# The minimum ahead of the gate's logarithm issued on GpSimd in place of VectorE, in an eight-sequence language-model layer on one core

## The chip, the cores and the metric

The kernel runs on one core of a Trainium2 chip, in one launch. The metric is the device time of that core in microseconds (us): from the start of the execution to its end. A core has five engines that each run their own list of instructions in order: TensorE (PE in the profile, with its weight loads as PEld), VectorE (DVE), ScalarE (ACT), GpSimd (POOL) and the queue engine SyncE (SP), which here only starts transfers. Engines order their work among each other by semaphores alone. GpSimd starts transfers too, those with an index list.

## The reference, cut to what matters

Eight sequences of 1024 tokens go through an embedding with adapted rows, a recurrent mixing block with a gate, and a feed-forward block for the 128 best-scored tokens of each sequence.

```python
h = _L0_tok_ref(x, W, delta, token_indices)                       # W_adapted[x]
h = h + _L0_attn_ref(_layernorm(h), Wx, Wg, bg, Wo, A, Dp)
h = h + _L0_ffn_ref(_layernorm(h), Wr, br, W1, b1, W2, b2)
# in _L0_attn_ref
gate = jax.nn.sigmoid(x @ Wg + bg)
delta = softplus(delta_bias[..., :, None] + B_ssm[..., None, :])
hst = exp(d_t * A) * hst + d_t * d_t                              # 32 heads x 128 states, 1024 steps
y_full = (y[..., None] + xg * Dp).reshape(b, l, dm) * gate
return y_full @ Wo
```

The gate is computed with the same function table as the rest: z = x Wg + bg, then e = exp(-z), then gate = exp(-ln(1 + e)). Before the logarithm, e is cut to 2^62 by a minimum. That minimum is what the change is about.

## The kernel before

**Passes.** The work is one software pipeline over the sequences. In pass b the kernel does three things at once: the part called pre for sequence b+1 (gather the rows, normalise, project, gate), the recurrence for sequence b (ssm), and the part called post for sequence b-1 (gate the result, multiply with Wo, normalise again), with the feed-forward block (ffn) of sequence b-2. Pass -1 has only pre. Passes 0 to 6 have pre and ssm, passes 1 to 8 post, passes 2 to 9 ffn. Each pass is 32 steps h = 0 to 31, one per head of the recurrence. A sequence has eight tiles of 128 tokens, t = 0 to 7; tile t of pre begins at step 1 + 3t (`pre_step`), tile t of post at step 6 + 3t (`post_step`).

**Order.** There is no scheduler. Each engine's program is a Python function `one(b, ...)` that walks over the 32 steps and writes out, in a fixed order, what falls due in each. An engine that meets a semaphore that is not yet there stops, with all that stands behind it.

**A head's step.** TensorE makes ps_z (line 606), ScalarE exponentiates it into u (472), takes the logarithm (481), squares (426) and exponentiates with A (431), VectorE runs the scan over 1024 time steps in `states` (880), and TensorE contracts four heads' states with C (617), of which VectorE picks the diagonal blocks and sums them (905, 910).

**Pre of tile t.** GpSimd gathers rows of W into emb (351) and lays adapted rows over them (358), two tiles at a time. VectorE takes the statistics (951, 954), ScalarE makes rstd (537, 539), VectorE makes xn (960). TensorE transposes it into ps_x (636), ScalarE makes xt_hi (492), VectorE xt_lo (924), TensorE projects into ps_p and ps_t (587). GpSimd multiplies xn by the skip weights (376, step 2 + 3t) and SyncE stores it as `skip` (292). ScalarE makes gate = exp(-ps_t) (521, step 4 + 3t), the minimum follows (967 before the change, VectorE, step 5 + 3t), then ScalarE's logarithm and exponential (546, 548, step 6 + 3t), and SyncE stores the gate (295). The tile `gate` has two buffers, by t mod 2.

**Post of tile t.** SyncE loads q_xd and q_gate (306, 307), GpSimd adds y (386) and multiplies the two (390, step 4 + 3t), TensorE transposes the product into ps_b (658), ScalarE makes yt_hi (499), VectorE yt_lo (931), TensorE multiplies with Wo, VectorE adds into q_h (975), normalises (977, 979, 984) and takes the router's dot product (990). GpSimd adds the normalised row into q_h (394, step 11 + 3t), and SyncE stores it (318) and, after that, loads the q_h of tile t + 2 (311) and then the q_xd of tile t + 3.

**Ffn.** VectorE ranks the tokens in steps 2 to 8 (lines 839 to 845), GpSimd gathers the chosen rows into fx in step 11 (402), TensorE runs the two products in steps 13 to 28, GpSimd adds the result to the output (408).

**The flag.** In step 26 VectorE looks for inputs that would overflow (1003, 1005), and at a pass's end every engine branches on the result. The two branches hold the same steps, so a program's list shows the recurrence's passes twice; one of them runs.

## Time and profile before

| | |
|---|---|
| Time, median of 3 runs | 1770.01 us (1766.45 to 1773.93) |
| The profiled execution: its own time | 1770.37 us |
| The profiled execution: span, first to last instruction | 1768.6 us |
| TensorE matmul busy | 1339.9 us, 76% of the span |
| VectorE busy | 1400.9 us, 79% |
| ScalarE busy | 1351.4 us, 76% |
| GpSimd busy | 640.3 us, 36% |
| Mean granted TensorE clock | 0.857 |

Three engines are busy for three quarters of the span, none for all of it. The chain that ended last divides accordingly: VectorE 32%, TensorE 29%, ScalarE 22%, issue 12%. So the share of one engine over the whole tells little, and the page has to be read by stretch of a pass. 1.8 us of the execution's own time lie outside the span.

### The profile page before, as it was taken

To read this page: it belongs to the slowest core of one execution; us is meant where nothing else is said; L and a number is where in the kernel's file an instruction comes from. 1 tells how busy PE (TensorE), PEld (TensorE's weight loads), DVE (VectorE), ACT (ScalarE), POOL (GpSimd) and SP (SyncE) were. 2 spreads that over 40 slices of the span, in tenths; PEclk is the share of its full clock that TensorE was granted. 3 is DMA by queue.
4 is the path that set the end of the run, shared out by engine and by line. 5 is a ranking of instruction groups with operands and counts; after the bars stand their busy time and mean duration, and the time that the engine had idled before them with its cause. 6 is when DMAs were issued, how large, how long until landed. Compare 5 with 4: busy or idle time off the path is not lost.

```text
span 1768.6 us, 25561 instructions
## 1 busy us (share of the span) xinstructions
PE 1339.9 (76%) x9282; PEld 932.7 (53%) x9282; DVE 1400.9 (79%) x2022; ACT 1351.4 (76%) x1921; POOL 640.3 (36%) x427
## 2 busy tenths in 40 slices
PE   1867758775798778896898778896898648847736
PEld 0645536553576446763676356753576336526424
DVE  6347778998997889888987989788987898794340
ACT  0479999998789878998799888997799869941201
POOL 3433115452343353444343543345433123222210
PEclk9988868997799978997799888997899768868958
DMA  3432113433245443654254433644265304443624
GB/s 121 131 97 72 43 43 114 141 122 134 82 131 175 153 139 100 199 158 136 78 183 159 161 125 96 197 155 138 67 214 159 116 30 150 161 131 125 203 83 137
DMA packets 140673, 228.06 MB, mean 129 GB/s; under 512 B 18240, under 2 KB 51520, under 8 KB 140516
## 3 DMA queue, kind: packets, MB, share of 16 engines
q1 hardware_dynamic: 128436, 205.02, 35.5%
q0 software_dynamic: 12080, 21.15, 4.6%
q8 instruction: 74, 1.21, 0.3%
q14 instruction: 83, 0.68, 0.1%
HBM read 156.74 MB, written 86.11 MB: 137 GB/s over the span
## 4 chain that ended last, share of the span: by engine, by line
DVE 32%; PE 29%; ACT 22%; issue 12%; DMA 3%; POOL 1%; SPq 0%; DVEq 0%; POOLq 0%; ACTq 0%
DVE states L880 12%; PE ps_t L587 5%; ACT u L472 5%; ACT u L431 5%; PE ps_b L587 4%; ACT states L426 4%; PE ps_f L723 3%; PE ps_p L587 3%; PE ps_z L606 3%; DVE one_hot L842 3%; PE ps_y L617 2%; DVE one_hot L839 2%; DVE picked L905 2%; PE ps_f L730 2%; ACT u L481 2%
## 5 line engine op out<-in xcount | busy, mean ns | idle before, releaser
L880 DVE TENSOR_TENSOR_SCAN states<-u,states 128x1024 f32<-128x1024 f32 x256 | 623.4, 2435 | 28.5 <-ACT u L431 28.3
L606 PE MATMUL ps_z<-db_parts,head_sel 64*128 64x512 f32 x512 | 145.2, 563 | 200.5 <-ACT u L472 168.2
L431 ACT ACTIVATE u<-u,a_t 128x1024 f32<-128x1024 f32 x256 | 293.3, 1146 | 0.3
L472 ACT ACTIVATE u<-ps_z 128x1024 f32<-128x1024 f32 x256 | 260.3, 1017 | 40.2 <-PE ps_z L606 40.0
L386 POOL TENSOR_TENSOR q_xd<-q_xd,y 128x512 f32<-128x512 f32 x64 | 101.2, 1581 | 491.5 <-DMA q_xd<-skip 454.9
L481 ACT ACTIVATE u<-u 128x1024 f32<-128x1024 f32 x256 | 270.1, 1055 | 0.3
L426 ACT ACTIVATE states<-u 128x1024 f32<-128x1024 f32 x256 | 270.3, 1056 | 0.0
L606 PEld LDWEIGHTS ps_z<-db_parts,head_sel 64*128 64x128 f32 x512 | 53.5, 206 | 294.9 <-ACT u L472 217.5
L617 PE MATMUL ps_y<-states,b_and_c 128*32 128x128 f32 x4096 | 166.8, 313 | 43.4 <-DVE picked L905 30.5
L376 POOL TENSOR_TENSOR xn<-xn,dp_row 128x512 f32<-128x512 f32 x64 | 97.0, 1515 | 253.1 <-PE ps_x L636 252.7
L617 PEld LDWEIGHTS ps_y<-states,b_and_c 128*32 128x32 f32 x4096 | 124.7, 124 | 90.5 <-issue 65.8
L394 POOL TENSOR_TENSOR q_h<-q_h,x 128x512 f32<-128x512 f32 x64 | 109.6, 1712 | 155.2 <-DVE x L984 155.2
L924 DVE TENSOR_TENSOR xt_lo<-ps_x,xt_hi 128x512 fp32r<-128x512 f32 x64 | 44.1, 689 | 113.2 <-ACT xt_hi L492 112.9
L730 PE MATMUL ps_f<-ffn_w,hid 128*128 128x512 f32 x256 | 128.1, 631 | 4.5 <-ACT hid L564 4.5
L723 PE MATMUL ps_f<-fxt,ffn_w 128*128 128x128 f32 x1024 | 124.0, 281 | 4.8 <-ACT hid L528 4.0
L723 PEld LDWEIGHTS ps_f<-fxt,ffn_w 128*128 128x128 f32 x1024 | 121.6, 197 | 8.6 <-issue 7.2
L587 PE MATMUL ps_b<-wo_hi,yt_hi 128*128 128x512 f32 x256 | 115.0, 449 | 9.7 <-DVE yt_lo L931 9.7
L358 POOL DMA_INDIRECT emb<-adapted,row_i x64 | 86.1, 1345 | 97.4 <-DMA emb<-W,id_i 86.0
L390 POOL TENSOR_TENSOR q_gate<-q_gate,q_xd 128x512 f32<-128x512 f32 x64 | 115.0, 1797 | 12.6 <-DMA q_gate<-gates 4.3
L587 PE MATMUL ps_t<-wg_hi,xt_hi 128*128 128x512 f32 x256 | 118.6, 463 | 0.0
L499 ACT ACTIVATE yt_hi<-ps_b 128x512 fp32r<-128x512 f32 x64 | 38.0, 594 | 99.0 <-PE ps_b L658 98.9
L587 PE MATMUL ps_t<-wg_hi,xt_lo 128*128 128x512 f32 x256 | 111.1, 434 | 0.0
(167 smaller groups left out, 2873.6 us busy)
## 6 DMA issues: line engine op xcount, KB each, us to landing
ffn_w<-W SPq DMA_DIRECT2D x128, 512.0 KB, 5.0
embedded<-emb SPq DMA_DIRECT2D x64, 256.0 KB, 3.6
skip<-xn SPq DMA_DIRECT2D x64, 256.0 KB, 3.1
gates<-gate SPq DMA_DIRECT2D x64, 256.0 KB
q_xd<-skip SPq DMA_DIRECT2D x64, 256.0 KB, 3.7
q_gate<-gates SPq DMA_DIRECT2D x64, 256.0 KB, 4.5
q_h<-embedded SPq DMA_DIRECT2D x64, 256.0 KB, 2.8
normed<-x SPq DMA_DIRECT2D x64, 256.0 KB, 4.3
```

The costliest lines, as they stand in the source:

```text
L390: pool.tensor_tensor(q_gate[:, t % 2, :], q_gate[:, t % 2, :], q_xd[:, 0, :], ALU.mult).then_inc(s_yf, 1)
L394: pool.tensor_tensor(q_h[:, t % 2, :], q_h[:, t % 2, :], x2[:, t % 2, :], ALU.add).then_inc(s_base, 1)
L426: act.activation(x[:, h // GROUP % 2, h % GROUP, :], u[:, i % RING, :], ACT.Square).then_inc(s_xa, 1)
L431: act.activation(u[:, i % RING, :], u[:, i % RING, :], ACT.Exp, scale=a_t[:, h:h + 1]).then_inc(s_a, 1)
L472: act.activation(now, z, ACT.Exp).then_inc(s_zr, 1)
L481: act.activation(now, now, ACT.Ln, bias=1.0).then_inc(s_d, 1)
L587: last = pe.matmul(psum, lhs[:, k, :], rhs[:, k, :], start=(k == 0 and j == 0), stop=(k == KC - 1 and j == 2 and not more))
L606: pe.matmul(ps_z[:, half, :], head_sel[low:low + 2 * H, h:h + 1].broadcast_to([2 * H, P]), db_parts[low:low + 2 * H, :], start=False, stop ...
L617: last = pe.matmul(ps_y[BLK * q:BLK * q + BLK, P * j:P * j + P], cs[c % 2][:, BLK * k:BLK * k + BLK], x[:, g % 2, :, BLK * k:BLK * k + BLK ...
L723: last = pe.matmul(ps_f[:, col:col + P], w[:, k, P * f:P * f + P], fxt[:, k, :], start=(k == 0), stop=(k == KC - 1))
L730: last = pe.matmul(ps_f[:, :], hid[:, f, :], w[:, j, :], start=(f == 0), stop=(f == FT - 1))
L880: dve.tensor_tensor_scan(s, u[:, i % RING, :], s, 0.0, ALU.mult, ALU.add).then_inc(s_scan, 1)
```

## The change

The minimum on `gate` is taken out of VectorE's program and put into GpSimd's. It stays in the same step (5 + 3t), waits for the same semaphore (s_ge, ScalarE's exponential at 521) and raises the same one (s_gm, for which ScalarE's logarithm at 546 waits). Nothing else changes.

```diff
@@ GpSimd, in one(), if pre: for t in range(TILES)
                             if h == pre_step(t) + 1:
                                 wait(pool, s_pt, n + 1)
                                 pool.tensor_tensor(xn[:, t % 2, :], xn[:, t % 2, :], dp_row[:, :], ALU.mult).then_inc(s_xd, 1)
+                            if h == pre_step(t) + 4:
+                                wait(pool, s_ge, n + 1)
+                                pool.tensor_scalar(gate[:, t % 2, :], gate[:, t % 2, :], BIG, None, ALU.min).then_inc(s_gm, 1)
@@ VectorE, in one()
-                    if pre:
-                        for t in range(TILES):
-                            n = TILES * (b + 1) + t
-                            if h == pre_step(t) + 4:
-                                wait(dve, s_ge, n + 1)
-                                dve.tensor_scalar(gate[:, t % 2, :], gate[:, t % 2, :], BIG, None, ALU.min).then_inc(s_gm, 1)
```

In GpSimd's list the first place to look at is pass -1, tiles 4 to 7 of pre, and the first rows of pass 0 (names in square brackets are semaphores: pre_t is TensorE's transpose of xn, gate_exp ScalarE's exponential of the gate, rows_even the landed gather). Before:

```order
L376 TENSOR_TENSOR xn<-xn,dp_row 128x512 [waits pre_t] x4
L351 DMA emb<-W,id_i 128x512 [waits xn_ready,rows_spilled_even]
L351 DMA emb<-W,id_i 128x512
L358 DMA emb<-adapted,row_i 128x512 [waits rows_even]
L358 DMA emb<-adapted,row_i 128x512
```

The change, from the same four multiplications on:

```order
L376 TENSOR_TENSOR xn<-xn,dp_row 128x512 [waits pre_t]
L379 TENSOR_SCALAR gate<-gate 128x512 [waits gate_exp]
L376 TENSOR_TENSOR xn<-xn,dp_row 128x512 [waits pre_t]
L351 DMA emb<-W,id_i 128x512 [waits xn_ready,rows_spilled_even]
L351 DMA emb<-W,id_i 128x512
L379 TENSOR_SCALAR gate<-gate 128x512 [waits gate_exp]
L358 DMA emb<-adapted,row_i 128x512 [waits rows_even]
L358 DMA emb<-adapted,row_i 128x512
```

Between two multiplications of xn there now stands a wait for ScalarE, and the two overlays that belong to the next sequence's first tiles stand behind the minimum of tile 7.

The second place is GpSimd in a pass with post, tiles 3 and 4 (x2_ready is VectorE's normalised row, post_load_odd the landed q_gate). Before:

```order
L390 TENSOR_TENSOR q_gate<-q_gate,q_xd 128x512 [waits y_gated,post_load_odd]
L358 DMA emb<-adapted,row_i 128x512 [waits rows_odd]
L358 DMA emb<-adapted,row_i 128x512
L376 TENSOR_TENSOR xn<-xn,dp_row 128x512 [waits pre_t]
L394 TENSOR_TENSOR q_h<-q_h,x 128x512 [waits x2_ready]
L386 TENSOR_TENSOR q_xd<-q_xd,y 128x512 [waits y_ready,post_load_xg]
```

The change:

```order
L393 TENSOR_TENSOR q_gate<-q_gate,q_xd 128x512 [waits y_gated,post_load_odd]
L358 DMA emb<-adapted,row_i 128x512 [waits rows_odd]
L358 DMA emb<-adapted,row_i 128x512
L379 TENSOR_SCALAR gate<-gate 128x512 [waits gate_exp]
L376 TENSOR_TENSOR xn<-xn,dp_row 128x512 [waits pre_t]
L397 TENSOR_TENSOR q_h<-q_h,x 128x512 [waits x2_ready]
L389 TENSOR_TENSOR q_xd<-q_xd,y 128x512 [waits y_ready,post_load_xg]
```

The minimum stands behind a product that waits for a transfer, and ahead of the multiplication of xn and of the addition into q_h, both of which SyncE waits for.

## Rows read from the trace of the kernel before

**Rows 1.** Page, part 1: busy us (share of the span) and instructions by engine.
```profile
PE 1339.9 (76%) x9282; PEld 932.7 (53%) x9282; DVE 1400.9 (79%) x2022; ACT 1351.4 (76%) x1921; POOL 640.3 (36%) x427
```
**Rows 2.** Windows of pass 4: us; busy PE, PEld, DVE, ACT, POOL; clock, DMA share, GB/s.
```profile
816.00:868.00 52.00, 37.58 (x248) 24.90 (x248) 46.55 (x86) 43.23 (x57) 23.40 (x17) 0.79 0.40 127
868.00:928.00 60.00, 59.31 (x450) 46.75 (x450) 53.43 (x81) 50.21 (x79) 23.68 (x17) 0.89 0.43 137
976.00:1010.00 34.00, 24.00 (x190) 13.42 (x188) 32.83 (x40) 30.32 (x40) 16.73 (x10) 0.92 0.35 121
```
**Rows 3.** Tile gate: ns min/median/max, first and last start us, form.
```profile
L967 DVE TENSOR_SCALAR gate<-gate x64: 393/416/1450, 51.8 to 1368.9; 128x512 f32<-128x512 f32 x64
```
**Rows 4.** Chain that ended last: start us, us; first and last of 13 such pieces.
```profile
299.89 1.34 DVE gate L967
...
1368.87 1.22 DVE gate L967
```
**Rows 5.** Scans (page, part 5; tile states), then timelines of POOL and DVE at 906.
```profile
L880 DVE TENSOR_TENSOR_SCAN states<-u,states 128x1024 f32<-128x1024 f32 x256 | 623.4, 2435 | 28.5 <-ACT u L431 28.3
```
```profile
L880 DVE TENSOR_TENSOR_SCAN states<-u,states x256: 2256/2281/4168, 116.9 to 1569.5; 128x1024 f32<-128x1024 f32 x128
```
```profile
906.00 1.30 POOL L376 TENSOR_TENSOR xn<-xn,dp_row 128x512 f32<-128x512 f32 x1
906.87 3.82 DVE L880 TENSOR_TENSOR_SCAN states<-u,states 128x1024 f32<-128x1024 f32 x1
907.24 1.29 POOL L394 TENSOR_TENSOR q_h<-q_h,x 128x512 f32<-128x512 f32 x1
```
**Rows 6.** Timelines of pass -1: start us, us, engine line; in brackets the idle time before.
```profile
49.19 1.27 POOL L376 TENSOR_TENSOR xn<-xn,dp_row 128x512 f32<-128x512 f32 x1 [2.79 <-PE ps_x L636]
...
58.60 1.24 POOL L358 DMA_INDIRECT emb<-adapted,row_i  x1 [0.30 <-issue]
...
101.45 1.01 POOL L358 DMA_INDIRECT emb<-adapted,row_i  x1 [0.30 <-issue]
```
```profile
50.16 0.58 ACT L521 ACTIVATE gate<-ps_t 128x512 f32<-128x512 f32 x1
...
60.19 0.63 ACT L546 ACTIVATE gate<-gate 128x512 f32<-128x512 f32 x1
...
63.68 0.60 ACT L492 ACTIVATE xt_hi<-ps_x 128x512 fp32r<-128x512 f32 x1 [2.20 <-PE ps_x L636]
```
```profile
101.42 0.49 DVE L967 TENSOR_SCALAR gate<-gate 128x512 f32<-128x512 f32 x1 [6.37 <-ACT gate L521]
...
104.37 1.26 DVE L951 BATCH_NORM_STATS2 stats<-emb 128x6 f32<-128x512 f32 x2
```
**Rows 7.** Timelines of DVE and ACT at the end of pass 4.
```profile
978.63 1.45 DVE L967 TENSOR_SCALAR gate<-gate 128x512 f32<-128x512 f32 x1
...
992.73 2.88 DVE L880 TENSOR_TENSOR_SCAN states<-u,states 128x1024 f32<-128x1024 f32 x1
```
```profile
991.09 1.14 ACT L431 ACTIVATE u<-u,a_t 128x1024 f32<-128x1024 f32 x1
```
**Rows 8.** Timelines of DVE and ACT early in pass 4, tile 0.
```profile
848.23 0.30 ACT L537 ACTIVATE rstd<-mv,small 128x2 f32<-128x2 f32 x1 [5.78 <-DVE mv L954]
```
```profile
858.96 0.69 DVE L924 TENSOR_TENSOR xt_lo<-ps_x,xt_hi 128x512 fp32r<-128x512 f32 x1
```
**Rows 9.** Timelines of POOL, ACT and PE in pass 2, tiles 0 and 3.
```profile
493.40 3.32 POOL L394 TENSOR_TENSOR q_h<-q_h,x 128x512 f32<-128x512 f32 x1
...
513.50 1.28 POOL L390 TENSOR_TENSOR q_gate<-q_gate,q_xd 128x512 f32<-128x512 f32 x1
...
516.26 1.02 POOL L358 DMA_INDIRECT emb<-adapted,row_i  x1 [0.31 <-issue]
```
```profile
519.84 0.66 ACT L546 ACTIVATE gate<-gate 128x512 f32<-128x512 f32 x1
```
```profile
517.03 0.65 PE L658 MATMUL ps_b<-ident,q_gate 128*128 128x128 f32 x4
```

## The prediction, made before the changed kernel ran

> **What bounds the kernel now.** I read the page's busy shares first: three engines at 76 to 79% and GpSimd at 36% [rows 1]. The reader is to see that no engine is the bound over the whole, and that GpSimd has time, but that this says nothing on when. So next come windows cut at the places where the chain of waits changes engine, in one full pass [rows 2]. From 816 to 868 us (router) VectorE is busy 46.6 of 52 us and from 976 to 1010 us (the pass's last steps) 32.8 of 34 us: it paces there. From 868 to 928 us TensorE is busy 59.3 of 60 us: VectorE's time is worth nothing there. The clock of TensorE is 0.79, 0.89 and 0.92 in the three. Of a pass of 193 us VectorE thus paces about 86 us, and of the eight minimums of a pass three fall into them (tiles 0, 1 and 7).
>
> Then the instruction itself. The minimum takes VectorE 0.39 us at least, 0.42 in the median, but up to 1.45 [rows 3]. The chain of waits holds it 13 times among the longer pieces, 9.8 us in all, from 299.89 to 1368.87 us [rows 4]. That sum is the most that taking it away can return on the chain as it stands.
>
> The long ones show the resource on which the change turns. GpSimd and VectorE exclude each other for some operations. At 906 us two GpSimd operations run back to back, 906.00 to 908.53, and the scan that starts at 906.87 takes 3.82 us in place of 2.28 [rows 5]: it waits until GpSimd is through. In the other direction GpSimd's addition at 493.40 takes 3.32 us [rows 9], where an undisturbed product takes 1.27 [rows 6]: a scan was on its way. And the minimum at 978.63 takes 1.45 us [rows 7], since a GpSimd product has to end first. Over 256 scans the mean is 2.435 and the median 2.281 us, so 0.154 x 256 = 39 us of waiting lie in the scans today [rows 5].
>
> **What is removed.** 64 minimums leave VectorE. On the chain:
> Tile 7 of passes 2, 3, 4 and 6 has the long form (1.22 to 1.45 us). In pass 4 VectorE then works without a pause to 1010 us, so all behind it could move up by 1.45. What is late next is ScalarE: the scan at 992.73 needs the operation that begins at 991.09 and ends near 992.2 [rows 7], which allows 0.5 us; the same scan now takes 2.88 us because a GpSimd addition is in the way, and an earlier start of that addition may give back up to 0.6 more. I take 1.0 us, between 0.5 and 1.45, for each of the four: -4.0. Passes 1 and 5 have the short form, 0.4 each, of which I take 0.3: -0.6.
> Tile 0 of passes 2 to 6 is on the printed chain with about 0.35 us, yet I count nothing. ScalarE starts at 848.23 on what VectorE had finished before the minimum, works through, and hands over xt_hi just before VectorE starts xt_lo at 858.96 [rows 8]: ScalarE holds that date whatever VectorE saves.
> Pass 1, tile 1, 1.34 us [rows 4]: the pass is mostly ScalarE's, I take 0.9: -0.9.
> Sum removed: -5.5 us (bounds -2.8 for 0.5 us at each of the four tile-7 places with 0.8 for the rest, and -9.8).
>
> **What is added.** GpSimd gets 64 operations on 128 x 512 fp32 with one input. No row shows one of that size. The lower bound is VectorE's 0.39 us for the same work [rows 3], the upper the two-input product of the same size, 1.27 us undisturbed [rows 6]; I take 0.8, in the middle, since one operand in place of two has to be read. The Trainium skill, GPSIMD Engine Reference, section on engine selection, says that operations with one input run at roughly line rate there; an estimate from that page's 1.2 GHz is 512 / 1.2 = 0.43 us, and by it the fills below would be some 0.4 us shorter each and the total near 1770. No run so far shows it.
>
> *Pass -1.* TensorE, ScalarE and VectorE hand each other one tile every 7.3 us, and GpSimd has to follow. Today it multiplies xn for tile 1 at 49.19, before ScalarE's exponential for tile 0 ends at 50.74 (50.16 + 0.58) [rows 6]; now it waits for it, runs the minimum to 51.6 and starts the multiplication 2.5 us later. The gathers and overlays behind it move by the same, so that the pair that ends at 59.84 [rows 6] ends at 62.3. The minimum of tile 1 stands behind it and ends at 63.1. ScalarE's logarithm, today at 60.19, and its exponential then end near 64.5, and xt_hi, on the chain at 63.68 [rows 6], waits: +0.9. Tile 3 repeats it with less: +0.5. Tile 7: VectorE's minimum starts at 101.42, as soon as the exponential is there; GpSimd is then in its overlay pair and ends it at 102.46 (101.45 + 1.01); the statistics, which wait for what it brings, follow at 104.37 and are on the chain to pass 0 [rows 6]. In the change the pair (two of 1.01 us and a gap of 0.3) begins only after the exponential and the minimum, at 102.3, and ends at 104.6: +2.2. Sum: +3.6 us, with 0.39 us +2.3, with 1.27 us +5.
>
> *The port, in the VectorE-paced stretches.* 18 minimums (three in each of passes 1 to 6) can stop a scan. The 256 GpSimd products of today cost the scans 39 us, 0.15 each, and the minimums, xn and x a like amount per product; 0.3 x 0.8 / 1.5 = 0.16 us each, some of which is slack: +2.0 (0 to +5).
>
> *ScalarE's wait.* The logarithm now waits for GpSimd. Mostly ScalarE comes long after the exponential, and GpSimd is there first. The tight place is tile 3. In pass 2 GpSimd is through its overlays at 517.28 (516.26 + 1.02) and the logarithm starts at 519.84, 2.6 us later [rows 9]; pass 5 reads the same, the others more. What delays GpSimd there is tile 2: the wait for the exponential and for a scan, the minimum and xn now stand ahead of the addition that today is done at 496.72 (493.40 + 3.32) [rows 9]. That scan ends near 495.6; minimum 0.8, xn and addition 1.27 each give 498.9, 2.2 us later, and SyncE hands that on. Then 2.2 + 0.8 against 2.6 is 0.4 us late in two passes, in TensorE's stretch, where ScalarE has idle time (50.2 of 60 us busy [rows 2]): +0.5 (0 to +3).
>
> **Sum.** -5.5 + 3.6 + 2.0 + 0.5 = +0.6 us. The profiled execution took 1770.4 us (span 1768.6 and 1.8 around it) and is 0.4 above the median. So 1771.0 us.
>
> **The rivals.**
> *Slower: GpSimd becomes late for TensorE.* In pass 2 TensorE transposes q_gate of tile 3 at 517.03; the product is done at 514.78 (513.50 + 1.28) [rows 9]: 2.2 us. The loop is: addition into q_h, store, load of q_h, store of skip, load of q_xd, sum, product, minimum, xn, addition. The 2.2 us above just fill the gap, and each further minimum in the loop adds 0.8. If one more scan falls between (2.3 us [rows 5]), TensorE waits in the stretch that it paces: 5 passes x 2.3 = +11.5, so 1782.5. It decides from a delay of 2.2 us in GpSimd's product on. Against it: part of the delay is absorbed where SyncE holds q_xd back for other reasons, and only tile 3 is that tight.
> *Slower: the port alone.* If each of the 48 minimums of passes 1 to 6 stopped VectorE for 0.33 us, and half of it counted, that is +8 in place of +2.0: 1771.0 + 6 = 1777. The Trainium skill, GPSIMD Engine Reference, introduction, calls GpSimd the wrong choice for ordinary elementwise arithmetic; this rival is what that rule would come to here.
> *Faster: the whole of the chain's minimums comes back.* -9.8 with the scans' waits unchanged and pass -1 at +1 gives 1770.4 - 8.8 = 1761.6; with fewer meetings between the engines it may be under 1761. For it: the long minimums are all caused by meetings. Against it: the same GpSimd product would then meet another operation.
> *The change does not do what it says:* that can't be; the list of instructions shows it.
>
> **How the numbers follow.** Forecast 0.60; late for TensorE 0.17; the port 0.12; all comes back 0.11. The range reaches from between the forecast's low end (1771.0 - 4.3 - 2.0 = about 1764.7) and the fast rival to the slower one: 1763 to 1782. A measurement of this kernel tells 0.5% (8.9 us) from no change; faster than that (under 1761.1) is 0.09, slower (over 1778.9) 0.19, between 0.72.
>
> **What would show it.** In the profile after: a GpSimd minimum of 0.8 us undisturbed; the statistics that stood at 104.37 near 107 to 108; ScalarE waiting for the minimum only in pass -1 and at tile 3; VectorE's busy time less by 43.6 us (64 minimums of 0.68 us mean) plus what the scans lose; TensorE's wait for q_gate unchanged. I am wrong if the GpSimd operation takes over 1.3 us, if TensorE waits for q_gate in passes 2 to 6, or if the scans' mean rises by more than 0.05 us.

## The result, and the profile after

| | before | after |
|---|---|---|
| median of the runs, us | 1770.01 (1766.45 to 1773.93) | 1795.02 (1790.34 to 1808.15) |
| ratio, with its 95% interval | | 1.015 [1.0106, 1.0194] |
| profiled execution, us | 1770.4 (span 1768.6) | 1808.15 (span 1806.4) |
| VectorE busy, us | 1400.9 | 1376.9 |

The kernel became slower, by 25 us in the median. The forecast was 1771.0, and 1795 lies outside its range of 1763 to 1782. The profiled execution of after is the slowest of its five, so its own distances are larger than the median's: 38 us more than before in the trace against 25 in the runs. It is read here for the kind of thing that happens; the sizes are taken from the ratios of the experiments. The change was also run a second time, beside later experiments ("the change, repeated": 1.0134 [1.0099, 1.017], its trace 18 us longer than before).

The busy shares of the changed kernel, and under them the shares of the chain of waits by engine:

```profile
PE 1353.8 (75%) x9282; PEld 946.8 (52%) x9282; DVE 1376.9 (76%) x1958; ACT 1351.4 (75%) x1921; POOL 787.4 (44%) x491
...
issue 20%; POOL 17%; ACT 16%; PE 16%; DVE 15%; DMA 13%; SPq 1%; POOLq 0%; ACTq 0%; DVEq 0%
```

The chain before read DVE 32%, PE 29%, ACT 22%, issue 12%, DMA 3%, POOL 1%. GpSimd went from 1 to 17%, transfers from 3 to 13%, "issue" from 12 to 20%, and VectorE lost half of its share. GpSimd is busy only 44% of the span and is nevertheless in the path. VectorE has 64 instructions fewer, yet its busy time fell by 24 us only, where the removed minimums had held 43.6. The mean granted clock of TensorE is 0.845 here and was 0.857 before, with 13.9 us more of matmul time; in the repeated execution it is 0.853, with 10.2 us less of matmul time than before, and that one is 18 us longer all the same. So the clock is not what makes the change slower, though it may have a part in the distance between its two traces (pass 1 below ran at 0.85 in the first and 0.89 in the second).

Now the groups of instructions: the moved minimum (busy us in total, mean ns of one, idle before them and what ended it), then with lowest/median/highest ns, and the scans.

```profile
L379 POOL TENSOR_SCALAR gate<-gate 128x512 f32<-128x512 f32 x64 | 151.4, 2365 | 210.4 <-ACT gate L524 209.9
...
L883 DVE TENSOR_TENSOR_SCAN states<-u,states 128x1024 f32<-128x1024 f32 x256 | 625.0, 2442 | 33.7 <-ACT u L434 33.2
```

```profile
L379 POOL TENSOR_SCALAR gate<-gate x64: 1481/2644/3574, 50.8 to 1407.9; 128x512 f32<-128x512 f32 x64
```

The shortest of the 64 takes 1.481 us, where VectorE's took 0.39 [rows 3], and more than the two-input product of the same size on the same engine, 1.27 [rows 6]. The median is 2.644 us: in this execution most are not undisturbed. In the repeated one the median is 1.523 and the mean 2.124 us, after 2.365 here, so how many meet a scan differs from run to run. The scans, on the other hand, have hardly moved: mean 2.442 after 2.435 [rows 5]. One VectorE group did get longer, the operation that writes xn: 47.1 us in total after 38.4. Where the two engines meet, it is now mostly GpSimd that waits.

The waits of the change (us in total, times, longest):

```profile
POOL gate L379 <- ACT gate L524: 209.9, 33, 15.5
...
ACT gate L549 <- POOL gate L379: 29.5, 10, 6.0
...
PE ps_b L661 <- POOL q_gate L393: 23.7, 9, 4.7
```

```profile
SPq L292 <- POOL xn L376: 363.8, 34, 25.5
SPq L318 <- POOL q_h L397: 313.9, 53, 15.9
```

The same before:

```profile
PE ps_b L658 <- POOL q_gate L390: 12.0, 4, 4.6
```

```profile
SPq L292 <- POOL xn L376: 238.6, 34, 25.3
SPq L318 <- POOL q_h L394: 158.0, 45, 7.1
```

And TensorE's wait in the repeated execution of the change:

```profile
PE ps_b L661 <- POOL q_gate L393: 11.5, 4, 5.3
```

Before, TensorE waited 12.0 us in 4 waits for q_gate and its weight loads 14.4 in 5, all of it in the last passes, which have no pre; now it is 23.7 in 9 and 27.8 in 11, of which 8.6 in 4 matmul waits lie in pass 1 and 3.2 in one in pass 3. But the repeated execution of the same kernel has 11.5 us in 4 waits, all in the last passes as before: TensorE's waits for q_gate do not go with the loss. ScalarE's logarithm waits ten times for the minimum, 29.5 us. SyncE, which stores q_h and the skip product and then loads for the next tile, waited 158.0 us for q_h and 238.6 for xn, and now 313.9 and 363.8 (296.2 and 363.0 in the repeated execution).

**The loop in the path.** This is a piece of the chain of waits in pass 2 (start, length, what):

```profile
576.13 1.26 POOL xn L376
577.39 3.21 POOL q_h L397
...
580.62 2.03 DMA out<-q_h
...
582.71 0.32 SPq L311
...
583.07 1.38 SPq L292
...
584.62 2.66 DMA q_xd<-skip
...
587.35 1.79 POOL q_xd L389
...
589.27 1.28 POOL q_gate L393
...
593.18 3.57 POOL gate L379
596.76 1.26 POOL xn L376
598.02 3.23 POOL q_h L397
```

From one addition into q_h (577.39) to the next (598.02) it takes 20.6 us, and the chain never leaves GpSimd, SyncE and the transfers. Each "..." is the little ones between (issue, and the semaphore wait of L196) and, at 590.56, 2.58 us of issue. The minimum at 593.18 takes 3.57 us, and the skip product and the addition stand behind it. In the trace this round is the chain for most of passes 1 and 2 (from 282 to 625 us) and parts of pass 3; before, GpSimd was 1% of the chain. In the repeated execution it is 17% again, and transfers 14%. That the chain runs through this round does not price it, however. Before, the same two additions of pass 2 lie 17.0 us apart (551.40 and 568.36) and the next 22.8 behind them (591.12); in the change it is 20.6 and 20.0, so over both rounds 40.6 against 39.7.

Where the 38 us of this execution lie is seen by cutting at the first exponential of the recurrence in each pass on ScalarE. "Place late" and "fast version" are experiments below; every column is one profiled execution, in us:

| pass | before | the change | the change, repeated | place late | fast version |
|---|---|---|---|---|---|
| -1 | 109.8 | 119.3 | 118.5 | 119.7 | 109.6 |
| 0 | 151.9 | 152.1 | 151.9 | 151.9 | 151.9 |
| 1 | 164.0 | 172.5 | 166.1 | 162.9 | 162.6 |
| 2 | 195.3 | 201.1 | 194.1 | 201.8 | 197.1 |
| 3 | 194.2 | 201.7 | 198.8 | 200.3 | 192.8 |
| 4 | 197.2 | 197.1 | 194.6 | 200.7 | 194.5 |
| 5 | 195.1 | 200.9 | 201.0 | 198.8 | 194.5 |
| 6 | 193.0 | 193.1 | 192.6 | 200.4 | 192.7 |
| rest | 368.2 | 368.7 | 369.1 | 365.7 | 368.2 |

Pass -1 costs 8.7 to 9.9 us each time it holds the moved minimums. Passes 1 to 6 together are 27.6 us longer in the first trace of the change and 8.4 in the second, and most of that comes in steps of 4 to 8 us, in passes that are not the same ones from one execution to the next. In passes 2 to 6 the steps go with one wait, that of ScalarE's logarithm for the minimum of tile 3. Where it is 3.9 to 4.2 us (passes 2, 3 and 5 of the first execution, 3 and 5 of the second), the pass is 4.6 to 7.5 us longer than before; where it is 0.4 to 1.8 us (4 and 6; 2, 4 and 6), the pass is not longer (-2.6 to +0.1). With the place late it is 4.1 to 6.4 us in all five, and all five passes are 3.5 to 7.4 us longer; in the fast version there is no such wait and none of the five is more than 1.8 us longer. What decides is a start by tenths of a microsecond: in the five long cases of the change a scan began 0.07 to 0.52 us ahead of the minimum, while in pass 4 the minimum began 0.08 and 0.09 us ahead of the scan and took 1.5 us. Pass 2 of the second execution, whose counterpart in the first is shown below under "Tile 3 of pass 2":

```profile
528.67 0.63 ACT L549 ACTIVATE gate<-gate 128x512 f32<-128x512 f32 x1 [0.39 <-POOL gate L379]
```

**Pass -1.** The first exponential of pass 0 on ScalarE marks its end. Before, in a timeline of ScalarE, whose last field is the idle time ahead and its releaser:

```profile
109.78 1.02 ACT L472 ACTIVATE u<-ps_z 128x1024 f32<-128x1024 f32 x1 [2.84 <-PE ps_z L606]
```

After, in the timeline of all engines, what stands on the way there:

```profile
50.77 1.51 POOL L379 TENSOR_SCALAR gate<-gate 128x512 f32<-128x512 f32 x1 [4.92 <-ACT gate L524]
52.26 1.29 POOL L376 TENSOR_TENSOR xn<-xn,dp_row 128x512 f32<-128x512 f32 x1
...
62.75 1.53 POOL L379 TENSOR_SCALAR gate<-gate 128x512 f32<-128x512 f32 x1
...
64.31 0.63 ACT L549 ACTIVATE gate<-gate 128x512 f32<-128x512 f32 x1 [4.09 <-POOL gate L379]
...
65.50 0.58 ACT L495 ACTIVATE xt_hi<-ps_x 128x512 fp32r<-128x512 f32 x1
...
102.83 1.07 POOL L351 DMA_INDIRECT emb<-W,id_i  x1
...
109.74 1.09 POOL L358 DMA_INDIRECT emb<-adapted,row_i  x1 [1.53 <-DMA emb<-W,id_i]
...
113.37 1.29 DVE L954 BATCH_NORM_STATS2 stats<-emb 128x6 f32<-128x512 f32 x2 [4.53 <-DMA emb<-adapted,row_i]
...
119.33 1.02 ACT L475 ACTIVATE u<-ps_z 128x1024 f32<-128x1024 f32 x1 [3.37 <-issue]
```

119.33 against 109.78: 9.55 us lost before the first scan. xn of tile 1 moved from 49.19 [rows 6] to 52.26, ScalarE waits 4.09 us for tile 1's minimum, which puts the next xt_hi at 65.50 in place of 63.68 [rows 6], and the gather, 94.18 before and 102.83 now, brings the statistics from 104.37 [rows 6] to 113.37.

**Tile 3 of pass 2.** The timeline of the changed kernel, all engines:

```profile
535.26 0.66 PE L661 MATMUL ps_b<-ident,q_gate 128*128 128x128 f32 x4
...
537.75 0.46 ACT L509 ACTIVATE proj<-ps_p 128x320 f32<-128x320 f32 x1
...
538.52 2.41 DVE L883 TENSOR_TENSOR_SCAN states<-u,states 128x1024 f32<-128x1024 f32 x1
...
538.84 3.37 POOL L379 TENSOR_SCALAR gate<-gate 128x512 f32<-128x512 f32 x1
...
542.25 0.63 ACT L549 ACTIVATE gate<-gate 128x512 f32<-128x512 f32 x1 [4.04 <-POOL gate L379]
```

A scan begins 0.3 us ahead of the minimum, which then takes 3.37 us. ScalarE, through with proj at 538.2, stands still for 4.04 us. TensorE takes q_gate at 535.26, 0.75 us after the product ended at 534.51; it had 2.2 us before [rows 9]. The Trainium skill, SBUF — State Buffer, section "SBUF: two separate sides", describes the two engines' shared access as an exclusive lock, taken for the whole instruction by whichever of the two starts first while the other waits; by that rule the minimum here is the scan's 2.41 us and then 1.48 us of work, and the trace agrees (538.52 + 2.41 + 1.48 = 542.41, and it ends at 538.84 + 3.37 = 542.21).

### The profile page after: what moved, and what is told of

Same layout as the page of the kernel before. It is cut to its first block, busy times and chain, and to the rows that moved or that the text cites. A ratio compares the mean times of both kernels' runs of the same rounds, so it can differ in the third digit from the quotient of the medians.

```text
span 1806.4 us, 25561 instructions
## 1 busy us (share of the span) xinstructions
PE 1353.8 (75%) x9282; PEld 946.8 (52%) x9282; DVE 1376.9 (76%) x1958; ACT 1351.4 (75%) x1921; POOL 787.4 (44%) x491
## 4 chain that ended last, share of the span: by engine, by line
issue 20%; POOL 17%; ACT 16%; PE 16%; DVE 15%; DMA 13%; SPq 1%; POOLq 0%; ACTq 0%; DVEq 0%
DVE states L883 6%; DMA q_xd<-skip 5%; ACT u L475 4%; POOL gate L379 3%; ACT u L434 3%; PE ps_b L590 3%; DMA emb<-W,id_i 3%; ACT states L429 3%; POOL emb L358 3%; DMA out<-q_h 3%; POOL q_xd L389 2%; POOL xn L376 2%; POOL q_h L397 2%; PE ps_t L590 2%; POOL q_gate L393 2%
## 5 line engine op out<-in xcount | busy, mean ns | idle before, releaser
L389 POOL TENSOR_TENSOR q_xd<-q_xd,y 128x512 f32<-128x512 f32 x64 | 91.3, 1427 | 425.5 <-DMA q_xd<-skip 388.6
L379 POOL TENSOR_SCALAR gate<-gate 128x512 f32<-128x512 f32 x64 | 151.4, 2365 | 210.4 <-ACT gate L524 209.9
L358 POOL DMA_INDIRECT emb<-adapted,row_i x64 | 93.3, 1457 | 83.9 <-DMA emb<-W,id_i 70.5
L590 PE MATMUL ps_p<-wx_hi,xt_hi 128*128 128x320 f32 x256 | 99.0, 387 | 20.3 <-DVE xt_lo L927 20.3
```

The costliest lines, as they stand in the source:

```text
L358: pool.indirect_dma_start(emb[:, t % 4, :], None, adapted_dram, bass.IndirectOffsetOnAxis(row_i[:, TILES * b + t:TILES * b + t + 1], 0), b ...
L379: pool.tensor_scalar(gate[:, t % 2, :], gate[:, t % 2, :], BIG, None, ALU.min).then_inc(s_gm, 1)
L590: last = pe.matmul(psum, lhs[:, k, :], rhs[:, k, :], start=(k == 0 and j == 0), stop=(k == KC - 1 and j == 2 and not more))
```

## The experiments

The theory after the result: the operation costs little by its amount and much by the place where it falls. It puts a wait and 1.5 to 3.5 us in front of GpSimd's skip product, additions and gathers, on which SyncE, TensorE and ScalarE wait. How much of it holds is told at the end of this part. The rivals: the shared access slows VectorE's scans; the amount of GpSimd work is what counts; it is pass -1 alone, or tile 3 alone. Ratios are to the kernel before on the same chip. The first four edits are against the kernel before, the others against the change; where GpSimd leaves a minimum out, VectorE makes it in its old place.

### The wait and the operation apart

The wait alone on GpSimd; the minimum stays on VectorE:

```diff
+                            if h == pre_step(t) + 4:
+                                wait(pool, s_ge, n + 1)
```

> The kernel before, with the minimum on VectorE as it was; GpSimd only waits for the gate's exponential at the place where the change puts the minimum. Theory L (loop): the chain after the change runs through GpSimd and SyncE (addition into q_h, store, load, q_xd, sum, product, minimum, xn), and it is late because the 1.48 to 3.5 us of the minimum stand in it behind the wait; the wait alone delays xn of the next tile but adds no work: 1771 to 1778 us. Rival W (wait): the blocked GpSimd queue is the whole cost: 1790 to 1800. Rival P (port): the cost is VectorE's scans held up by GpSimd: 1770, nothing.

Measured: 1773.94 us, 1.0052 [1.0035, 1.0069]. Pass -1 is 3.1 us longer, and the skip product takes its time instead, since it now starts when the exponential is done and a scan is under way: mean 2.101 us, against 1.515 before (SyncE's wait for it grows from 238.6 to 325.1 us in total). But VectorE pays too, in a way that the change cannot have: its own minimum and GpSimd's skip product are now released by the same exponential. The minimum's median grows from 0.416 to 1.220 us, its total from 43.6 to 58.6.

Then the operation alone, on a buffer that nobody reads, without a wait for the gate:

```diff
+        spare = sb("spare", [P, 2, DM])
...
+                                wait(pool, s_spare, n)
+                                pool.tensor_scalar(spare[:, t % 2, :], spare[:, t % 2, :], BIG, None, ALU.min).then_inc(s_spare, 1)
```

> The kernel before, with the minimum on VectorE as it was; GpSimd in addition runs a minimum of the same size on a tile of its own at the place of the change, without a wait for ScalarE. Theory L: each of the 64 lengthens GpSimd's part of the loop by 1.5 us or more, but it can start earlier, in time that GpSimd has free: 1775 to 1788 us, product to TensorE's transpose closer than before at tile 3. Rival W: 1770. Rival P: all of the change's cost and more, since VectorE keeps its own minimum: 1795 to 1805, with the scans' mean over 2.50 us.

Measured: 1779.7 us, 1.0068 [1.0043, 1.0092]. Here the scans' mean is 2.475 us, 0.04 above before; of the other runs only the one that leaves pass -1 to VectorE has as much (2.476).

Both, with VectorE still making the true minimum, so that ScalarE never waits for GpSimd:

```diff
+                                wait(pool, s_ge, n + 1)
+                                wait(pool, s_spare, n)
+                                pool.tensor_scalar(spare[:, t % 2, :], spare[:, t % 2, :], BIG, None, ALU.min).then_inc(s_spare, 1)
```

> The kernel before, with the minimum on VectorE as it was; GpSimd waits for the gate's exponential and then runs a minimum of the same size on a tile of its own. ScalarE does not wait for GpSimd. Theory L: what costs is GpSimd's lateness for TensorE and SyncE, so nearly all of the change's 25 us are here: 1790 to 1805. Rival A (ScalarE's wait for GpSimd at the logarithm, in pass -1 and at tile 3, is what costs): 1772 to 1780 here.

Measured: 1790.4 us, 1.0123 [1.0098, 1.0149]. The chain of this kernel has the loop in it, with about half of GpSimd's share in the change, and SyncE waits as long as there, without any wait of ScalarE for the minimum:

```profile
DVE 23%; PE 21%; ACT 19%; issue 17%; DMA 10%; POOL 9%; SPq 1%; POOLq 0%; DVEq 0%; ACTq 0%
```

```profile
PE ps_b L665 <- POOL q_gate L397: 18.5, 8, 4.2
```

```profile
SPq L294 <- POOL xn L379: 364.6, 34, 25.3
SPq L320 <- POOL q_h L401: 316.5, 55, 14.4
```

Wait 0.52% and operation 0.68% add up to 1.20%, and both together measure 1.23%. The change has 1.34% and 1.5% in its two measurements, and the intervals overlap: a loss of nearly this size is there without any wait of ScalarE for the minimum. How much of it is also in the change is not settled by it. These three kernels keep VectorE's own minimums, and here too they are held up (51.5 us in total after 43.6), a cost that the change does not have.

### What the removal is worth

The minimum left out altogether, so that ScalarE waits for the exponential only:

```diff
-                                wait(act, s_gm, n + 1)
+                                wait(act, s_ge, n + 1)
...
-                                dve.tensor_scalar(gate[:, t % 2, :], gate[:, t % 2, :], BIG, None, ALU.min).then_inc(s_gm, 1)
```

> The kernel before without any minimum: ScalarE's logarithm waits for its exponential alone. It shows what the 64 operations on VectorE are worth. By the prediction's sum for what is removed: 1764 to 1766 us (5.5 us less, at most 9.8 less). A rival in which VectorE's saved 43.6 us come back in proportion to its share of the chain (32%) gives 14 us less, 1756.

Measured: 1765.39 us, 0.9978 [0.9963, 0.9993], or -3.9 us (0.22% of 1768). That is what taking 64 minimums off VectorE gives when nothing is added elsewhere, of 43.6 us of busy time.

One part of it, tile 7, tried by itself, against the change: GpSimd makes the minimum of tile 7 in passes 1 to 6, VectorE all the others.

```diff
+                            if b >= 1 and t == 7 and h == pre_step(t) + 4:
```

> GpSimd makes the minimum of tile 7 in passes 1 to 6 only, VectorE all others. The prediction's step: 1.0 us gained in four passes and 0.3 in two: 1763 to 1766 us, 4.6 us less than before. Rival: what follows on VectorE is held by GpSimd's additions just as the minimum was, and the gain is under 2 us: 1766 to 1769.

Measured: 1769.39 us, 1.0005 [0.9985, 1.0025]. Nothing of the 4.6 us counted for these six places comes back. The measurement holds what is removed and what is added in one. The timeline of pass 4, VectorE and GpSimd:

```profile
983.26 1.53 POOL L379 TENSOR_SCALAR gate<-gate 128x512 f32<-128x512 f32 x1
...
984.75 1.29 POOL L397 TENSOR_TENSOR q_h<-q_h,x 128x512 f32<-128x512 f32 x1
985.15 3.04 DVE L883 TENSOR_TENSOR_SCAN states<-u,states 128x1024 f32<-128x1024 f32 x1
```

The scan at 985.15 takes 3.04 us, 0.76 more than the median, behind two GpSimd operations that follow each other.

### The length of the operation

Half the columns of the tile; the other half goes uncut into the logarithm:

```diff
-                                pool.tensor_scalar(gate[:, t % 2, :], gate[:, t % 2, :], BIG, None, ALU.min).then_inc(s_gm, 1)
+                                pool.tensor_scalar(gate[:, t % 2, 0:256], gate[:, t % 2, 0:256], BIG, None, ALU.min).then_inc(s_gm, 1)
```

> The change with the minimum on GpSimd over 256 of the 512 columns; the other half of the gate is not cut. Place and wait are those of the change. Theory L2: the operation takes 0.8 to 0.9 us undisturbed in place of 1.48, 0.65 less in each turn of the loop and in each tile of pass -1: 1780 to 1786. If the wait and the order alone were the cost: 1793 to 1796.

Lowest, median and highest ns of the half-width form:

```profile
L379 POOL TENSOR_SCALAR gate<-gate x64: 835/885/2917, 51.4 to 1385.6; 128x256 f32<-128x256 f32 x64
```

0.835 against 1.481 us: 0.646 us for 256 columns, 2.5 ns each, and 0.19 us that do not depend on the width. The time: 1793.08 us, 1.0146 [1.0094, 1.0198]. The mean of the operation fell to 1.60 us, from 2.37 and 2.12 in the two executions of the change. Pass -1 is 1.8 to 2.6 us shorter in its trace (116.7 us), and yet no saving can be measured, in an interval of one per cent. The expectation of 1780 to 1786 us failed, and the one for the wait and the order alone (1793 to 1796) holds by the median; the interval allows both.

### The place in the step

The same 64 minimums, moved to the end of GpSimd's step, behind sum, product, skip product and the addition:

```diff
-                            if h == pre_step(t) + 4:
-                                wait(pool, s_ge, n + 1)
-                                pool.tensor_scalar(gate[:, t % 2, :], gate[:, t % 2, :], BIG, None, ALU.min).then_inc(s_gm, 1)
...
+                    if pre:
+                        for t in range(TILES):
+                            n = TILES * (b + 1) + t
+                            if h == pre_step(t) + 4:
+                                wait(pool, s_ge, n + 1)
+                                pool.tensor_scalar(gate[:, t % 2, :], gate[:, t % 2, :], BIG, None, ALU.min).then_inc(s_gm, 1)
```

> The change with GpSimd's minimum at the end of its step: behind the multiplication of xn and the addition into q_h in place of ahead of them. GpSimd does the same work and ScalarE waits for it. Theory L2 (wait and length add up because they stand ahead of what SyncE and TensorE wait for): xn and q_h go out without the exponential, so most of the 25 us go: 1773 to 1782 us, with ScalarE's wait for the minimum larger at tile 3. Rival (GpSimd has too much work, wherever it stands): 1790 to 1797. Rival A (ScalarE's wait at the logarithm is what costs): more than the change, over 1795.

Measured: 1805.12 us, 1.0203 [1.0161, 1.0246], slower still, where 1773 to 1782 was expected. Its waits, of ScalarE and TensorE and then of SyncE:

```profile
ACT gate L552 <- POOL gate L400: 32.9, 8, 6.4
...
PE ps_b L664 <- POOL q_gate L390: 11.8, 4, 5.7
```

```profile
SPq L292 <- POOL xn L376: 250.5, 33, 25.2
SPq L318 <- POOL q_h L394: 167.0, 44, 8.6
```

TensorE's wait for q_gate and both waits of SyncE are back near the values of before, and GpSimd's share of the chain falls from 17 to 6%. The loop is mostly gone, yet the loss is not: what is left of it goes by way of ScalarE, which was the rival's condition for a time over 1795. GpSimd and ScalarE at tile 3 of pass 2:

```profile
527.26 1.30 POOL L376 TENSOR_TENSOR xn<-xn,dp_row 128x512 f32<-128x512 f32 x1
528.52 1.30 POOL L394 TENSOR_TENSOR q_h<-q_h,x 128x512 f32<-128x512 f32 x1
529.77 3.50 POOL L400 TENSOR_SCALAR gate<-gate 128x512 f32<-128x512 f32 x1
...
533.31 0.63 ACT L552 ACTIVATE gate<-gate 128x512 f32<-128x512 f32 x1 [4.88 <-POOL gate L400]
```

The next kernel takes pass -1 out of the change, which keeps its place in the step:

```diff
-                            if h == pre_step(t) + 4:
+                            if b >= 0 and h == pre_step(t) + 4:
```

> The change in passes 0 to 6 alone; in pass -1 VectorE keeps the minimum. In the profile pass -1 became 9.5 us longer (109.5 to 119.0 us up to the first exponential of the recurrence). If that is a cost of its own: 9.5 us less than the change, 1783 to 1788. If it is slack that later passes take back: 1793 to 1796.

Measured: 1804.37 us, 1.0186 [1.0141, 1.0231]. Leaving pass -1 as it was saves nothing, though the change had lost 9.55 us in it. In the trace pass -1 is back at 110.8 us, but passes 1 to 6 are 32 us longer than before. Neither of the two times named beforehand came. The same exception with the late place (the block as above, behind the additions):

```diff
+                            if b >= 0 and h == pre_step(t) + 4:
```

> late_in_step with pass -1 given back to VectorE, tile 3 left on GpSimd. If the two costs of late_in_step add up, pass -1 is 10 us of it and tile 3 the rest: 1792 to 1797 us, and the difference to late_not_tile3 is 25 us for five waits and what they move. If pass -1's delay is taken back later: 1802 to 1806.

Measured: 1799.71 us, 1.0181 [1.0153, 1.0208], with 24.3 us of waiting by ScalarE for the minimum in five waits, the longest 4.9 us: tile 3 in passes 2 to 6. The time lies between the two that were expected.

### Tile 3

First the late place, with VectorE keeping pass -1 and tile 3 of passes 2 to 6; GpSimd has the other 51 minimums:

```diff
+                            if b >= 0 and not (b >= 2 and t == 3) and h == pre_step(t) + 4:
```

> late_in_step with two places given back to VectorE: pass -1 and tile 3 of passes 2 to 6. GpSimd keeps 51 of 64 minimums. Theory T3: the cost of late_in_step is ScalarE's wait at tile 3 (4.9 us in pass 2's trace, five passes) and pass -1 (9.9 us); without them 1764 to 1772 us. Rival (amount of GpSimd work, or port): still over 1785.

Measured: 1765.34 us, **0.9977 [0.9967, 0.9988]**. It is faster than both kernels of this case. Its minimums on GpSimd (lowest, median and highest ns):

```profile
L400 POOL TENSOR_SCALAR gate<-gate x51: 1474/1661/3476, 129.3 to 1367.7; 128x512 f32<-128x512 f32 x51
```

GpSimd is busy 768.5 us, 19 less than in the change, and ScalarE waits nowhere for a GpSimd minimum. With 51 of 64 operations on GpSimd the kernel gains 0.23%, as much as with no minimum at all. So the amount of work is not the cost. The kernel before this one (1.0181) differs from it by five minimums alone, those of tile 3, and was run beside it on the same chip: behind GpSimd's other work they cost 2.0%, some 36 us for 24.3 us of waits of ScalarE. This is the clearest cost in the case.

The order of the change, with tile 3 given back:

```diff
-                            if h == pre_step(t) + 4:
+                            if not (b >= 2 and t == 3) and h == pre_step(t) + 4:
```

> The change (minimum ahead of xn and of the addition into q_h) with tile 3 of passes 2 to 6 given back to VectorE. The loop through SyncE keeps the wait and the other minimums, pass -1 its 9.5 us. Theory T3 with both ends: tile 3 is where the loop is tight for TensorE and for ScalarE alike, so most of passes 2 to 6 comes back, while pass -1 and pass 1 (8.5 us longer in the profile) stay: 1778 to 1788 us. Rival: the loop alone, whatever tile: 1790 to 1796.

Measured: 1788.54 us, 1.0093 [1.0062, 1.0124]. ScalarE's waits fall from 29.5 us in ten to 11.4 in five, and nine tenths of a per cent are left. In its trace 10.1 us of that lie in pass -1 (119.9 us), and passes 1 to 6 together are 8.3 us longer than before, as in the repeated execution of the change (8.4); its interval overlaps that of the repeated change too. So in this order the return of tile 3 is not shown to save anything.

The reverse, tile 3 of passes 2 to 6 alone on GpSimd:

```diff
-                            if h == pre_step(t) + 4:
+                            if b >= 2 and t == 3 and h == pre_step(t) + 4:
```

> The change's order, but GpSimd makes the minimum of tile 3 in passes 2 to 6 only (5 of 64); VectorE makes the other 59. If tile 3 is a cost by itself, 5 minimums cost 5 x 2 to 5 us: 1778 to 1792. If it is late only because the minimums of tiles 0 to 2 have already made GpSimd late (the 2.2 us of the prediction's step): 1766 to 1773.

Measured: 1767.05 us, 1.0007 [0.9996, 1.0017].

```profile
517.90 1.54 POOL L379 TENSOR_SCALAR gate<-gate 128x512 f32<-128x512 f32 x1
...
519.48 0.64 ACT L549 ACTIVATE gate<-gate 128x512 f32<-128x512 f32 x1 [0.44 <-POOL gate L379]
```

Alone, tile 3 makes ScalarE wait 0.44 us and costs nothing that can be measured. It becomes 4 to 5 us late only in kernels where GpSimd makes the minimums of the earlier tiles too, and then when a scan begins just ahead of it.

And the change once more, beside these:

> The change itself once more, beside the next three on the same chip: 1790 to 1800 us, ratio about 1.015, if chips and executions agree. Over 1800 would say that the 25 us depend on the execution, and that first_pass_kept (1.019) can't be set against the 1.015 of another chip.

Measured: 1791.26 us, 1.0134 [1.0099, 1.017], in line with the first 1.015.

### Pass -1

The late place, tile 3 of passes 2 to 6 on VectorE, and pass -1 on GpSimd: it differs from the fast version by the eight minimums of pass -1 alone. The two were run on different chips, each against the kernel before on its own.

```diff
+                            if not (b >= 2 and t == 3) and h == pre_step(t) + 4:
```

> late_not_tile3 with pass -1 on GpSimd again: GpSimd makes 59 of 64 minimums, VectorE tile 3 of passes 2 to 6. The difference to late_not_tile3 (0.9977) prices pass -1 alone. Its trace length says 9.9 us: 1773 to 1777, ratio 1.003 to 1.004. If later passes take it back, as first_pass_kept seemed to say: 1764 to 1768.

Measured: 1778.1 us, 1.007 [1.005, 1.009], against 0.9977. Eight operations cost 0.93% of the time by the ratios (16 us), and 12.9 us by the spans of the two profiled executions (1776.7 and 1763.8). The first exponential of pass 0 stands at 119.41 us in it and at 109.56 in the fast version, so 9.85 us are in pass -1 itself; pass 5 is 3.5 us longer (198.0 after 194.5 us), and that is the rest.

### What the place in the step is worth

Three pairs of kernels leave the same minimums to GpSimd and differ only in the place, in front of or behind the other work of the step:

| on GpSimd | in front | behind |
|---|---|---|
| all 64 | 1.015 [1.0106, 1.0194] and 1.0134 [1.0099, 1.017] | 1.0203 [1.0161, 1.0246] |
| 56, without pass -1 | 1.0186 [1.0141, 1.0231] | 1.0181 [1.0153, 1.0208] |
| 59, without tile 3 of passes 2 to 6 | 1.0093 [1.0062, 1.0124] | 1.007 [1.005, 1.009] |

In none of them is the place behind shown to be faster, and with all 64 it looks slower. So the theory holds in part: the amount of work is not the cost, and behind the other work it is two groups of minimums that cost, tile 3 and pass -1: with both given back 1.0203 becomes 0.9977. That the loop through SyncE costs something by itself, beyond being what the chain is made of, is not shown. The fast version's counterpart, 51 minimums in front, was not run.

## Why the prediction missed, step by step

The two steps that failed most are the fills of pass -1, +3.6 us in the sum and 9.55 and 8.67 in the two traces, and what was added in passes 1 to 6, +2.5 us against -5.5 for what is removed, so -3.0 together: the traces have +27.6 and +8.4 there.

- **"I take 0.8", the length of the operation: wrong.** It takes 1.48 us, above both ends of the bounds (0.39 and 1.27). The two-input product was not an upper bound for a one-input operation. The Trainium skill, GPSIMD Engine Reference, engine selection, has one-input operations at roughly line rate, which made an estimate of 0.43 us; the trace disagrees by a factor of 3.4, and the measurement decides.
- **"Pass -1 ... Sum: +3.6": the mechanism right, the size wrong.** The three places named are those in the trace. Tile 1 was to delay xt_hi by 0.9 us and did so by 1.8; after tile 3 the delay is 3.7 where 1.4 was counted, before tile 7's minimum it is 5.25, and the statistics, expected near 107 to 108, stand at 113.37, 9.0 late. The steps used 0.8 us for the minimum, and took each tile's delay by itself, where each gather starts behind all the waits and minimums before it. It came to +9.55 in the trace, and on top of the fast version to 13 to 16 us with what follows.
- **"ScalarE's wait ... +0.5 (0 to +3)": place right, size wrong.** In passes 2 to 6 the wait at tile 3 is 4.04, 3.91, 1.80, 4.10 and 0.40 us in the first execution, and 0.39, 4.22, 1.78, 4.20 and 0.39 in the second, where the working had 0.4 in two passes. The long ones have a scan ahead of the minimum, and the passes that hold them are 4.6 to 7.5 us longer. The working let a scan delay tile 2 but not the tile 3 minimum itself. With tile 3 alone on GpSimd the wait is 0.44 us; the agreement with 0.4 is chance, since the working for that case would be 0.8 us in a gap of 2.6 and no wait.
- **"GpSimd becomes late for TensorE", given 0.17, at 1782.5: this rival had the path, but not what it does to TensorE.** Its loop is the chain after, from the addition over store, loads, sum, product and minimum back to the addition. The text said that it decides from a delay of 2.2 us; an operation of 1.48 us behind a scan alone is 3.4, so it was decided by the number above. Its effect did not come: TensorE's waits for q_gate in passes 2 to 6 are one of 3.2 us, in pass 3, and 8.6 us in pass 1, which the rival did not name, and in the repeated execution there are none at all before the last passes. Wait and operation, with ScalarE's part taken out, cost 1.23%, with some of it on VectorE's own minimum; the late place takes the loop out of the waits and saves nothing. What the loop costs by itself stays open.
- **"-4.0 and -0.6 for tile 7": wrong.** Tile 7 alone measures 1.0005 [0.9985, 1.0025]. In pass 4 VectorE's saving is given back to the next scan, behind two GpSimd operations in a row; the prediction allowed up to 0.6 us for that and still took 1.0 of 1.45. The whole removal is worth 3.9 us in place of 5.5, so that total was near, but the six places that made up most of it do not show it. (The interval of 0.9978 allows 1.2 to 6.5 us.)
- **"The port ... +2.0": about right for VectorE.** The scans' mean rose by 0.007 us and not by 0.05, so the rival of 1777 is out. But the same meetings have another side, GpSimd's: its operation has a mean of 2.37 and 2.12 us in the two executions, after 1.48 undisturbed.
- **"VectorE busy time less by 43.6 us": wrong**, 24.0. The other VectorE work grew by 19.6 us in that execution; the scans account for 1.6 of it and xn for 8.7. The kernel without any minimum reads 1377.1 us as well, so the smaller fall is not due to the work added on GpSimd.
- **Right:** the removal is worth little (0.22% for 43.6 us of work), the first sign of trouble is in pass -1 and at tile 3, and VectorE's scans don't lose. Tile 0 counted at nothing was not tried by itself.

**What stays open.** The costs do not add up, and neither the loop's own cost nor the place's is shown. In the order of the change, leaving pass -1 on VectorE did not save its 9.55 us (1.0186 [1.0141, 1.0231] against 1.0134 to 1.015 for the change); in the fast version the same eight operations cost 16 us. The late place costs 1.0203 with pass -1 and 1.0181 [1.0153, 1.0208] without. Half the width saves nothing measurable. The executions of the change differ by 18 us (1790.34 to 1808.15) where those of before differ by 7.5, and in the table above pass 2 is 201.1 us in one and 194.1 in the other execution of the same kernel, with 4.04 and 0.39 us of waiting at tile 3. The wait at tile 3 is not the whole of it either: with tile 3 given back, pass 3 is still 4.4 us longer than before. One reading is that once GpSimd's round is late enough, by whichever of several delays, a pass falls into a longer round with VectorE's scans, and that taking away one of the delays does not bring it back. That is only argued; it was not tried to start each pass afresh.

## What to carry to other kernels

When an instruction moves to an engine with time to spare, price its queue there and not its own length: what it waits for, what stands behind it and who waits for that. Leaving on the old engine the 13 of 64 operations whose result is wanted at once, with the others behind GpSimd's other work, turned a loss of 1.3 to 1.5% into a gain of 0.23%, as much as leaving the minimum out. The later place alone saved nothing in three pairs of kernels, so look first for the consumers that wait. And a bound from another operation of the same size is no bound for an operation that no row shows: keep the range open above it.

## What the runs showed of the hardware

A one-input minimum against a constant on GpSimd, 128 x 512 fp32, takes 1.48 us, of which 2.5 ns per column and 0.19 us fixed; the two-input product of the same size takes 1.27 to 1.31 us on GpSimd, and its addition in L389 1.06 us. VectorE does the minimum in 0.39 us. With a scan just begun it takes 3.35 to 3.57 us on GpSimd. An operation on the shared access that is longer for GpSimd than for VectorE by a factor of 3.8 made the scans no slower on the average (2.435 to 2.442 us, and 2.398 in the fast version), while GpSimd's own operation went from 1.48 us undisturbed to a mean of 2.37 and 2.12 us in the two executions of the change: where the two met, it was mostly GpSimd that waited, as at 538.52. VectorE's minimum, in turn, goes from a median of 0.416 to 1.220 us when it and a GpSimd product are released by the same semaphore.
